# A written-out first block of 384 keys in the first cross attention, and another order of the first loads

### What does this kernel compute?

```python
xn = (x - mu) * rsqrt(var + eps) * ln_gamma + ln_beta      # x is 256 x 256
q = xn @ Wq                                                # 16 heads of 64
k, v = split(context @ Wkv)                                # context is 4096 x 192
dots = einsum('bhnd,bhmd->bhnm', q, k) * 64 ** -0.5
attn = softmax(where(mask, dots, -inf))
x = x + einsum('bhnm,bhmd->bhnd', attn, v) @ Wo + bo
```

### What was edited?

The two-stage turn becomes a first block of 384 keys that is written out ahead of the loop, and a loop over blocks of 512 keys. With this input the loop still runs once, so 896 keys are read as before, in the order 3 tiles and 4 tiles. The first block has no running maximum, no factors and no sums: its maxima go straight to `nm_new`, its sums of exponentials straight to `l_run`, its values are copied to `o_acc`. The two pairs and the turn that are not there are no longer computed. Each context load is one DMA in place of three (the last 64 rows of the context are stored twice in DRAM for that). At the start ACT's queue issues identity and columns, SP's queue issues mask and Wq in halves by turns, eight of the idle transposes run ahead of xn's and eight behind, the count is taken after the first quarter of the query projection, and `find_range` has two instructions fewer. PE waits for `q_ready` after the keys of pair 0 and not before. ACT loads the table of the exponential by an extra activation early. Most of POOL's clearing goes away. At the end `values(-1)` moves ahead of the spreading of the reciprocals, and DVE scales all pairs after adding the last values.

```diff
 sync:
             sp.dma_start(x_res ...).then_inc(x_in, 16)
-            sp.dma_start(ident ...)
-            sp.dma_start(mask_w ... both halves).then_inc(mask_in, 16)
-            sp.dma_start(columns ...)
-            sp.dma_start(wq, a["Wq"] ...).then_inc(weights_in, 16)
+            for t, (lo, hi) in enumerate(((0, 2 * P), (2 * P, 8 * P))):
+                sp.dma_start(mask_w.bitcast(U32)[:, t, 0:S2 // 4], a["mask"][t * P:(t + 1) * P]).then_inc(mask_in[t], 16)
+                sp.dma_start(wq[:, :, lo:hi], a["Wq"]...[:, :, lo:hi]).then_inc(wq_in[t], 16)
...
-                sp.dma_start(ctx_a[:, 0:size], ...)
-                for k in range(2):
-                    sp.dma_start(ctx_b[64 * k:64 * k + 64, 0:size], ...)
+                sp.dma_start(ctx_ab[:, :, 0:size], a["ctxT"].rearrange("(k p) n -> p k n", p=P)[:, :, bass.ds(at, size)]
+                             ).then_inc(ctx_landed, 16)
 tensor:
-            turn_xn(pe, 1, (bank[0], bank[1]))
-            for k in range(14):
+            turn_xn(pe, 1, (bank[0], bank[1]), spare=8)
+            for k in range(8):
                 nc.tensor.transpose(bank[3]..., ident, ident)
-            pe.wait_ge(blocks_seen, 1)
-            (the count)
-            pe.wait_ge(weights_in, 16)
+            pe.wait_ge(wq_in[0], 16)
             pe.wait_ge(xnT_ready, 2)
             for m in range(8):
+                if m == 2:
+                    pe.wait_ge(wq_in[1], 16)
                 (four instructions of the projection)
+                if m == 1:
+                    pe.wait_ge(blocks_seen, 1)
+                    (the count)
...
-            pe.wait_ge(q_ready, 4)
+            pe.wait_ge(ctx_landed, 16)
+            keys_and_values(0, FIRST)
+            pe.wait_ge(q_ready, 4)
+            keys_and_values(1, FIRST)
+            for p in range(XP):
+                scores(p, 0, FIRST, 0, 0)
+                if p == XP - 1:
+                    first_values(p - 2)
+                if p >= 1:
+                    turn(p - 1, 1, FIRST, 0, 0)
+                if 2 <= p < XP - 1:
+                    first_values(p - 2)
+                scores(p, 1, FIRST, 0, 0)
+                turn(p, 0, FIRST, 0, 0)
+                if p + 2 < XP:
+                    keys_and_values(p + 2, FIRST)
+            pe.wait_ge(pads_set, 4)
             with pe.Fori(0, n_turns) as i:
-                for stage in range(2):
+                (one stage of KT_PER = 4 tiles, with turn_factors and values as before)
+            turn_factors(-2, end8, end16)
+            values(-2, KT_PER, end8, end16)
+            turn(-1, 1, KT_PER, end16, end32)
+            turn_factors(-1, end8, end16)
             pe.wait_ge(l_ready, 1)
             (transposes of the reciprocals, L625)
+            values(-1, KT_PER, end8, end16)
             (their spreading, L635)
-            values(-1, TILES[1], n_turns * 16, n_turns * 32)
 scalar:
+            act.dma_start(ident[:, :], a["ident"]).then_inc(ident_in, 16)
+            act.dma_start(columns[:, :], a["columns"]).then_inc(columns_in, 16)
             take_root(act, 1)
+            nc.scalar.activation(alpha[:, 0, 0, 0, 0:TT], var[:, :], ACT.Exp, scale=0.0)
...          (first block: exps without factors; loop: exps and factors as before)
 vector:
-            nc.vector.memset(nm_run ...), nc.vector.memset(l_blk ...)
-            step(nc.vector.memset(o_acc, 0.0))
+            step(nc.vector.memset(o_acc[:, XP - 2:XP], 0.0))
...
+            def first_values(p):
+                dve.wait_ge(o_psum, p + 1)
+                nc.vector.tensor_copy(o_acc[:, p, :], bank[6 + p % 2][:, 0:T]).then_inc(o_added, 1)
...
+            for p in range(XP):
+                maxima(p, 0, FIRST, 0, nm_new).then_inc(nm_ready, 1)
+                if p >= 2:
+                    first_values(p - 2)
+                maxima(p, 1, FIRST, 0, nm_new).then_inc(nm_ready, 1)
+                turned_half(p, FIRST, 0)
+                if p + 2 < XP:
+                    copy_values(p + 2, FIRST, 0)
...
-            for p in range(XP - 1):
-                scale_output(p)
-            add_values(-1, n_turns * 16)
-            scale_output(XP - 1)
+            add_values(-1, end8)
+            for p in range(XP):
+                scale_output(p)
 gpsimd:
-            nc.gpsimd.memset(prob[:, 1], 0.0)                        # 1024 columns
-            nc.gpsimd.memset(probT, 0.0)                             # 4096 columns
-            nc.gpsimd.memset(v_blk[:, :, 1024 - 4 * XD:1024], 0.0)   # 1024 columns
+            nc.gpsimd.memset(prob[:, 1, :, FIRST * P:BLK], 0.0)      # 256 columns
+            nc.gpsimd.memset(probT[:, 0, :, FIRST], 0.0)             # 512 columns
+            nc.gpsimd.memset(probT[:, 1, :, FIRST], 0.0)             # 512 columns
+            nc.gpsimd.memset(v_blk[:, FIRST, 1024 - 4 * XD:1024], 0.0)   # 256 columns
```

More of the change, by code:

```diff
@@ L28 @@
 KT_PER = BLK // P
-TILES = (4, 3)
-OFFSET = (0, 4 * P)
-TURN = sum(TILES) * P
-PER = TURN // GRP
-NTURN = (GROUPS + PER - 1) // PER
+FIRST = 3
+PER = BLK // GRP
+BEGUN = FIRST * P // GRP
+NTURN = (GROUPS - BEGUN + PER - 1) // PER
 PAD = 1024
@@ L260, in build @@
         stat = sb("stat", [P, 4, TT, LH])
[L261 to L262 removed]
+        ctx_ab = sb("ctx_ab", [P, 2, BLK])
+        ctx_a, ctx_b = ctx_ab[:, 0], ctx_ab[:, 1]
         bias_h = sb("bias_h", [P, TT, BLK], BF16)
@@ L529, in _ @@
                     mm.then_inc(q_psum, 1)
+                if m == 1:
+                    pe.wait_ge(blocks_seen, 1)
+                    for t in range(TT):
+                        mm = nc.tensor.matmul(bank[2][0:1, 0:GROUPS], lhsT=ones[:, 0:1], rhs=seen[:, t, :],
+                                              start=t == 0, stop=t == TT - 1)
+                    mm.then_inc(blocks_counted, 1)
             def keys_and_values(p, tiles):
@@ new lines, in _ @@
+            copy_keys(0, FIRST, 0)
+            copy_keys(1, FIRST, 0)
+            act.wait_ge(pads_set, 4)
+            for p in range(XP):
+                sums = l_run if p < XP - 2 else l_blk
+                if p == XP - 1:
+                    exps(p, 0, FIRST, 0, 0, sums)
+                if p >= 1:
+                    for e in range(2):
+                        turned_half(p - 1, 1, e, FIRST, 0)
+                if p < XP - 1:
+                    exps(p, 0, FIRST, 0, 0, sums)
+                exps(p, 1, FIRST, 0, 0, sums)
+                turned_half(p, 0, 0, FIRST, 0)
+                if p + 2 < XP:
+                    copy_keys(p + 2, FIRST, 0)
@@ new lines, in _ @@
+            with act.Fori(0, n_turns) as i:
+                base8 = act.snap(i * 8 + 8)
+                base16 = act.snap(i * 16 + 16)
+                base32 = act.snap(i * 32 + 32)
+                copy_keys(0, KT_PER, base8)
+                for e in range(2):
+                    turned_half(-1, 1, e, KT_PER, base32)
+                copy_keys(1, KT_PER, base8)
+                for p in range(XP):
+                    if p == XP - 1:
+                        exps(p, 0, KT_PER, base16, base32, l_blk)
+                        factors(p, 0, base16)
+                    if p >= 1:
+                        for e in range(2):
+                            turned_half(p - 1, 1, e, KT_PER, base32)
+                    if p < XP - 1:
+                        exps(p, 0, KT_PER, base16, base32, l_blk)
+                        factors(p, 0, base16)
+                    exps(p, 1, KT_PER, base16, base32, l_blk)
+                    factors(p, 1, base16)
+                    turned_half(p, 0, 0, KT_PER, base32)
+                    if p + 2 < XP:
+                        copy_keys(p + 2, KT_PER, base8)
@@ L1377, in _ @@
+                nc.vector.tensor_copy(rng_i[:, 1:2], n)
+                nc.vector.tensor_scalar(rng_i[:, 0:1], last, 0.0, begin, ALU.max, ALU.min).then_inc(range_set, 1)
             layer_norm(dve, step, kept, xn, after=xn_ready)
@@ new lines, in keep_maxima @@
+            def keep_maxima(nth):
+                nc.vector.tensor_copy(nm_run[:, :, :, :], nm_new[:, :, :, :]).then_inc(run_kept, 1)
+                dve.wait_ge(run_kept, nth)
+            set_bias(within(first * GRP, S2 - GRP), FIRST, 1)
+            copy_values(0, FIRST, 0)
+            copy_values(1, FIRST, 0)
+            for p in range(XP):
+                maxima(p, 0, FIRST, 0, nm_new).then_inc(nm_ready, 1)
+                if p >= 2:
+                    first_values(p - 2)
+                maxima(p, 1, FIRST, 0, nm_new).then_inc(nm_ready, 1)
+                turned_half(p, FIRST, 0)
+                if p + 2 < XP:
+                    copy_values(p + 2, FIRST, 0)
@@ new lines, in _ @@
+            dve.wait_ge(nm_ready, 2 * XP)
+            keep_maxima(1)
+            with dve.Fori(0, n_turns) as i:
+                base8 = dve.snap(i * 8 + 8)
+                base16 = dve.snap(i * 16 + 16)
+                base32 = dve.snap(i * 32 + 32)
+                set_bias(within(first * GRP + FIRST * P + i * BLK, S2 + FIRST * P - BLK), KT_PER, i + 2)
```

(14 more changed lines are left out.)

254 lines of the change are left out of this document (105 added, 149 removed).

### Where does the old version spend its time?

How to read it: one execution, slowest core, us unless ns; L and a number is a source line. 1 busy time by engine, 2 the same in 40 slices (tenths; PEclk the granted TensorE clock), 3 DMA queues, 4 the chain that set the end, 5 groups by cost and what they waited for, 6 DMA issues and landing times.

```text
span 454.6 us, 8310 instructions
## 1 busy us (share of the span) xinstructions
PE 427.6 (94%) x3102; PEld 306.5 (67%) x3102; DVE 276.1 (61%) x945; ACT 172.2 (38%) x443; POOL 6.4 (1%) x9
## 2 busy tenths in 40 slices
PE   3999999999999899978899999999899999899997
PEld 3645554555555488855658899898746669787774
DVE  7257676766767664788689899520336555464333
ACT  2346656646566503777223320000123333324110
POOL 5000000000000000000000000000000000000000
PEclk9999999999999899999999999999999999999999
DMA  8500000100005919000069600019492000000000
GB/s 297 159 2 1 1 0 2 35 2 1 1 1 156 315 30 407 27 1 3 1 204 375 226 2 4 1 25 301 98 373 91 1 0 3 0 1 0 1 1 23
DMA packets 23769, 36.09 MB, mean 79 GB/s; under 512 B 1711, under 2 KB 20529, under 8 KB 23089
## 3 DMA queue, kind: packets, MB, share of 16 engines
q1 hardware_dynamic: 23728, 35.56, 23.3%
HBM read 35.29 MB, written 0.26 MB: 78 GB/s over the span
## 4 chain that ended last, share of the span: by engine, by line
PE 50%; issue 41%; DVE 5%; ACT 2%; POOL 1%; POOLq 0%; DVEq 0%
PE bank L870 6%; PE bank L835 6%; PE bank L861 6%; PE bank L1068 6%; PE bank L957 5%; PE bank L932 3%; PE bank L937 2%; PE bank L1082 2%; PE bank L825 2%; PE bank L946 1%; PE bank L1086 1%; PE bank L716 1%; PE bank L651 1%; POOL region_d L1906 1%; DVE region_g L1539 1%
## 5 line engine op out<-in xcount | busy, mean ns | idle before, releaser
L1140 ACT ACTIVATE region_g<-bank,nm_new 128x512 f32<-128x512 f32 (+1 forms) x64 | 40.0, 629 | 35.9 <-DVE nm_new L1415 34.8
L1410 DVE CUSTOM_DVE_ANT_0 bank<-bank,bias_h 128x512 f32<-128x512 f32 (+1 forms) x64 | 38.7, 647 | 7.3 <-issue 7.3
L560 PEld LDWEIGHTS bank<-ident,region_g 128*128 128x128 f32 x230 | 24.5, 140 | 22.1 <-issue 12.8
L594 PE MATMUL bank<-region_a,qT 64*128 64x512 f32 (+1 forms) x128 | 32.5, 568 | 0.8 <-ACT region_g L1140 0.8
L560 PE MATMUL bank<-ident,region_g 128*128 128x128 f32 x230 | 32.5, 281 | 0.8 <-ACT region_d L1126 0.8
L577 PE MATMUL bank<-region_d,region_a 128*64 128x256 f32 x248 | 31.6, 395 | 0.0
L350 ACT ACTIVATE root<-var 128x2 f32<-128x2 f32 x6 | 1.2, 204 | 79.6 <-DVE var L360 79.6
L870 PE MATMUL bank<-region_u,region_g 128*128 128x256 f32 x128 | 28.7, 382 | 0.0
L1126 ACT COPY region_d<-bank 128x384 f32<-128x384 f32 (+1 forms) x50 | 24.8, 531 | 9.8 <-PE bank L560 9.8
L835 PE MATMUL bank<-xnT,region_d 128*128 128x256 f32 x128 | 28.0, 379 | 0.0
L835 PEld LDWEIGHTS bank<-xnT,region_d 128*128 128x128 f32 x128 | 24.2, 190 | 3.7 <-issue 0.5
(11 more groups left out here) (343 smaller groups left out, 791.3 us busy)
## 6 DMA issues: line engine op xcount, KB each, us to landing
region_d<-in_downT SPq DMA_DIRECT2D x2, 2048.0 KB, 9.5
region_u<-in_up SPq DMA_DIRECT2D x2, 2048.0 KB, 11.0
region_a<-in_ctx SPq DMA_DIRECT2D x1, 3072.0 KB, 14.4
region_d<-in_ctxT SPq DMA_DIRECT2D x1, 2048.0 KB, 10.8
region_d<-in_ctxT SPq DMA_DIRECT2D x2, 1024.0 KB, 16.1
region_u<-in_wg SPq DMA_DIRECT2D x1, 1728.0 KB, 7.3
region_u<-in_wu SPq DMA_DIRECT2D x1, 1728.0 KB, 11.9
region_a<-in_wd SPq DMA_DIRECT2D x1, 1664.0 KB, 14.6
```

The costliest lines, as they stand in the source:

```text
L560: mm = nc.tensor.transpose(bank[4 + e][:, k * P:(k + 1) * P], prob[:, u % 2, e, k * P:(k + 1) * P], ident[:, :])
L594: mm = nc.tensor.matmul(bank[2 * s + e][:, 0:size], lhsT=qT[own, p, t * P:(t + 1) * P], rhs=keys[own, p, 0:size], start=True, stop=True)
L1140: nc.scalar.activation(prob[:, u % 2, e, 0:tiles * P], bank[2 * s + e][:, 0:tiles * P], ACT.Exp, scale=-1.0, bias=nm_new[:, p, t, e:e + 1] ...
L1410: ins = nc.vector.tensor_tensor_reduce(bank[2 * s + e][:, 0:size], bank[2 * s + e][:, 0:size], bias_h[:, t, 0:size], -1.0, 3e38, ALU.add, ...
```

### How fast was the old version?

| | |
|---|---|
| median of 3 runs | 457.32 us (456.39 to 457.38) |
| the profiled execution | 456.38 us |
| its span | 454.6 us |
| mean granted clock | 0.995 |
| PE busy | 427.6 us (94%) |
| DVE busy | 276.1 us (61%) |
| ACT busy | 172.2 us (38%) |
| POOL busy | 6.4 us (1%) |

### What was expected?

Inside the blocks PE was taken as the bound, outside them chains. Terms of -2.4 - 0.7 - 1.5 - 1.9 - 0.4 + 0.3 + 0.3 = -6.3 us gave 450.1 profiled, 451.0 median; range 448.6 to 454.5.

### Faster or slower?

Change in run time: -1.5%.

The changed kernel takes 449.39 us (median, 448.40 to 450.37) against 456.86 us for the kernel before: a ratio of 0.9849, 95% interval 0.9809 to 0.9889, so 1.5% faster. Its profiled execution took 450.37 us with a span of 448.8 us.

The account below looks back on a forecast made before the run.

Parts of the forecast that it names:

- (a): Start: with less clearing of `o_acc`, DVE's layer norm waits only for x's landing at 3.43; gain 0.3 us.
- (b): Start: DVE's variance (0.80 us) waited for POOL's memset, which is now shorter; gain 0.63 us, bounds 0 and 0.63.
- (c): Start: six fewer idle transposes behind xn's save 1.4 us; the projection's first eight instructions start near 9.3.
- (d): Start: PE's clock level in the projection decides whether `range_set` comes at 13.6 or 15.4, against 14.20.
- (e): Start: one context load behind the range lets first keys start at 17.4 or 19.2, against 20.55; gain taken 2.4 us.
- (f): First block: the turn of a pair that is not there, six transposes, goes; gain 0.7 us.
- (g): First block: two absent pairs' values go, 3.6 us, less 2.1 of waits at pairs 0 and 1; gain 1.5.
- (h): First block: factors of pairs 0 to 5 need no transposes, 0.31 us each; gain 1.9 us, bounds 0 and 2.2.
- (k): End of the last block, four tiles and reordered values: between 0.3 us gained and 1.0 lost, taken as 0.3 lost.
- R1: First block: the chain of DVE and ACT takes over from PE as bound, 454.4 us; chance 0.16.
- R2: Clock stays low through the projection and falls again in the first block, 453.7 us; chance 0.16.
- R3: Everything at its good bound: high clock early, full clock at the end, shorter first waits; 449.0 us, chance 0.14.

Follow-up runs that it names:

- before_fill: The kernel before with seven transposes of the identity in PE's 0.86 us wait at the end of its last block; 456.82 us, ratio 0.9988.
- after_again: The changed kernel timed once more, nothing altered; 449.82 us, ratio 0.9854.
- old_start: The changed kernel with the old loads, count, projection order, idle transposes and first-keys wait, and without the early exponential; 453.41 us, ratio 0.9923.
- combo: The changed kernel with the count after the first 128 projection columns and the identity's load back on SP's queue behind x's; 449.27 us, ratio 0.9874.
- pool_long: The changed kernel with POOL's long clearings of probT and the values put back; 451.1 us, ratio 0.9877.
- extra: The changed kernel with two identity transposes ahead of each product by values of pairs 0 to 5 in the first block; 452.52 us, ratio 0.9937.
- old_tail: The changed kernel with the old order at the end, last pair's factor transposes and product behind the spreading; 450.33 us, ratio 0.9864.
- no_table: The changed kernel without the early exponential on ACT, nothing else altered; 452.35 us, ratio 0.9936.
- fill_wait: The changed kernel without the early exponential, with 14 identity transposes in PE's wait for the first turn; 452.31 us, ratio 0.9916.

### Why was the prediction right, and where it was off?

It said 451.0 with a range of 448.6 to 454.5, and faster; 449.39 lies in the range and just under the forecast's own lower end of 449.6. Taken execution for execution, 456.38 less 6.3 made 450.1, and the profile after took 450.37. That this fits to 0.3 comes partly from errors that cancel: against the terms the end gained 1.2 more, the blocks 0.7 more, the start 0.5 less, and later code gave 1.9 us back, most of it in one half-clock stretch.

Part of it is luck of the clock as well. In work alone the gain is smaller than the forecast of 6.3. With the full clock at the end on both sides it is 1.5 at the start (the means below), 4.2 in the blocks and nothing at the end (5.64 in before_fill, 5.65 in the changed kernel), 5.7 in all, and the executions with a mean granted clock of 0.998 or more differ by 5.2. The median of 449.39 stands between two of four executions that lost clock (450.3 and 450.4) and two that did not (448.4 and 448.5), which the sum had not foreseen.

(a) Wrong in sign. I argued from the issue time of x, whose landing I held at 2.7 us. It took 3.2 (3.3 in after_again), and DVE started 0.25 later instead of 0.3 earlier. With the old loads it landed in 2.8 and DVE started at 3.65 (old_start); with the identity between x and the mask, 3.0 and 3.80 (combo). The step that failed is that a load's duration was kept while other loads were moved up behind it.

(b) Right: 0.80 us became 0.17, and pool_long brings the wait back. The Trainium skill's rule (SBUF — State Buffer, "SBUF: two separate sides") locks the pair for a whole instruction and names only some of DVE's instructions as users of it. The trace agrees: DVE's variance stood until POOL's instruction was done, to 0.03 us, and the batch norm instructions beside it did not.

(c) The number is right, 9.38 for 9.3, by two errors that cancel. With its own terms the sum is 11.30 - 0.9 - 1.4 = 9.0, not 9.3. And xn's transposes started 0.48 us earlier (6.76 for 7.24) and not 0.9, because (a) failed.

(d), (e) Both bounds nearly occurred, 17.4 and 19.2. Six profiled executions with the changed order of the start put the first keys at 17.96, 18.14, 18.65, 18.68, 19.16 and 19.35, without touching that order; the clock's rise fell at another time in each. Their mean is 18.66, and the kernel before has 20.55 and 19.70, mean 20.1. So the gain is about 1.5 in the mean and was 1.87 in the pair of profiles, against 2.4 in the sum. What I didn't count is that the 20.55 was itself from a late rise. The new bound, the context load, was named rightly; it waited 0.74 and took 3.2 us in place of 2.8.

(f), (g) Right in kind: waits at pairs 0 and 1 alone. By idle time and the gap inside the turns they cost 0.85 + 0.35 + 2 x 0.24 = 1.7 us, where I had 2.1.

(h) A little too high. A transpose costs 0.12 us in the stream, by extra, so 12 are 1.46 us, not the 1.9 that I took from the way between two rows.

(i) Right: 0.83 us of idle PE became 0.31 at one pair and none at the other, a gain of 0.5 for 0.4.

(j) The entry of the loop cost nothing that shows: 0.3 too pessimistic.

Together the blocks gained 4.23 with the longer last chunk paid, where the prediction's terms give 4.2 - 0.65 = 3.55. The terms above explain about half of the difference of 0.7; the rest I haven't traced.

(k) The term that was mis-sized: 0.3 lost, measured (with the 0.65 left to the block) 1.58 gained where 0.35 was expected. The bounds had both clocks in them, and I took the middle. What came was 1.00 throughout. old_tail shows that the order of the end is 0.16 us of it, and before_fill that the kernel before needs 5.64 us for the same way at the full clock, so the rest is the clock. Why old_tail, with nearly the idle time of the kernel before, kept its clock isn't settled: the three-tile block and the moment at which the kernel gets there differ too.

The table load: the text priced the lost cover at 1.3 us. It is 2.9 in the profile of no_table: 1.3 of wait and 1.7 of half clock behind the wait. In the nine profiles with the early exponential the waits of 0.85 and 0.35 left the clock at 1.00.

The rivals. R1, the chain of DVE and ACT as the bound, is refuted by extra. R2's fall in the first block was seen in both profiles with a wait of 2.1 us that nothing filled (old_start, no_table) and in none of the nine with 0.85. The Trainium skill (TensorE: Matmul & The Clock Gate, Part 1) has it that an idle array is gated down and activity releases it. The profiles of no_table and fill_wait agree, which differ in 14 idle transposes and by 0.56 against 1.00 in the granted clock; the times of fill_wait don't confirm it. R3 gave 449.0, nearest to the median, by the end's full clock, though not by all of its conditions. R4 and R5 didn't come.

### What carries over to other kernels?

Compare executions stage by stage, and count the half-clock stretches of each before a difference is put down to an edit: here one stretch is 1.7 us, as much as most terms of the change. Where a wait was filled with idle transposes the profile showed the full clock, and yet the whole run gained nothing in either case (before_fill, fill_wait), so time such a filling over many executions before it is kept; real work removed from PE, as in the first block, stays a gain. When a load is moved in front, price the loads that it now runs beside.

### What was not expected of the hardware?

The half-clock stretches wander. Those at the last stores are left out here. Of the fourteen profiled executions (two kernels and twelve runs) one had such a stretch at 156.6 (the kernel before), five at 404 to 410, four at 190 to 196, two behind the scores of pair 0, and four had none between the start and the last stores; two had two of them. Each was about 3.4 us long. Before_fill had none at 156.6 and two at places where before ran at 1.00, although PE was busy there for only 10.39 of 13 us from 190 on. No run here says what chooses the place, or whether filling one place moves the stretch to another.

The rise at the start moves from one execution to the next as well, by 1.4 us in the first keys with the same instructions; and the granted clock of these stretches reads 1.00 already while the instructions still run at half pace, so the pace is to be read from the instructions (the first eight of L521: 2.00 to 3.34 us).
